# Starting the second layer of a feed-forward stage ten ticks sooner, with seven PSUM banks for the first layer's opening chunks

## The diff under test

The second layer follows 54 ticks behind the first instead of 64. The first 42 chunks of the first layer go round seven PSUM banks (0 to 6) instead of three, and their taps round eight buffers of 384 numbers instead of four; the eight buffers lie where the second layer's weights will go, so the load of these weights moves from the start of the stage to tick 45, behind the 42nd SiLU. ScalarE makes the first tap of these chunks three ticks ahead. From chunk 42 on, three banks and four buffers are used as before, since banks 0 to 3 then belong to the second layer.

```diff
-LAG = 2
+LAG = 54
 W1T = HC * NP
-FT = HC * (NP + LAG)
+FT = HC * NP + LAG
 TAIL = 12
 
+NF1 = 42
+W1_BANK = [(4, 5, 6, 0, 1, 2, 3)[f % 7] if f < NF1 else 4 + f % 3 for f in range(W1T)]
+W1_PREV = [max((g for g in range(max(f - 8, 0), f) if W1_BANK[g] == W1_BANK[f]), default=None) for f in range(W1T)]
+
+
+TAP_AT = [max(f - 3, 0) if f < NF1 else f for f in range(W1T)]
+
+
+def cv_prev(f):
+
+    if f < NF1:
+        return f - 8 if f >= 8 else None
+    return f - 4 if f >= NF1 + 4 else None
+
+
 
 def y_done(p, tt):
 
-    return HC * (p + LAG) + (HC * tt + HC - 1) // NTT[p]
+    return HC * p + LAG + (HC * tt + HC - 1) // NTT[p]
...
-    cv, _ = alloc("cv", [128, 4, 384], F32, at=xv_off)
+    cv4, _ = alloc("cv4", [128, 4, 384], F32, at=xv_off)
+    cv8, _ = alloc("cv8", [128, 8, 384], F32, at=gate_off + 16384)
...
+    def cv(f, n):
+        return cv8[:, f % 8, 0:n] if f < NF1 else cv4[:, f % 4, 0:n]
...
-                if tick == NS + 1:
+                if tick == F0 + NF1 + 3:
                     E.wait_ge(s_mm, steps_done(NS))
+                    E.wait_ge(s_silu, NF1)
                     E.dma_start(out=m2_t[:].bitcast(BF16), in_=m2_d).then_inc(s_m2l, 16)
...
-                if 0 <= f < W1T:
-                    hc, n = f % HC, PER[f // HC]
-                    E.wait_ge(s_w1, f + 1)
-                    if f == 0:
-                        E.wait_ge(s_x1b, NV)
-                        E.wait_ge(s_x1s, 16 * (NV - NSTART))
-                        E.wait_ge(s_wsc, 1)
-                    if f >= 4:
-                        E.wait_ge(s_silu, f - 3)
-                    E.activation(cv[:, f % 4, 0:n], ps[:, 4 + f % 3, 0:n], AF.Copy, scale=cw[:, 3 * hc:3 * hc + 1]).then_inc(s_tap, 1)
+                for i in range(max(f, 0), min(f + 4, W1T)):
+                    if TAP_AT[i] == f:
+                        hc, n = i % HC, PER[i // HC]
+                        E.wait_ge(s_w1, i + 1)
+                        if i == 0:
+                            E.wait_ge(s_x1b, NV)
+                            E.wait_ge(s_x1s, 16 * (NV - NSTART))
+                            E.wait_ge(s_wsc, 1)
+                        if cv_prev(i) is not None:
+                            E.wait_ge(s_silu, cv_prev(i) + 1)
+                        E.activation(cv(i, n), ps[:, W1_BANK[i], 0:n], AF.Copy, scale=cw[:, 3 * hc:3 * hc + 1]).then_inc(s_tap, 1)
...
-                    if f >= 3:
-                        E.wait_ge(s_st2, f - 2)
+                    if W1_PREV[f] is not None:
+                        E.wait_ge(s_st2, W1_PREV[f] + 1)
+                    elif W1_BANK[f] < 4:
+                        E.wait_ge(s_ev, NPS - 1 + W1_BANK[f] // 2)
                     for kc in range(DC):
-                        mm = E.matmul(ps[:, 4 + f % 3, 0:w], m1_t[:, hc, 128 * kc:128 * kc + 128], k3w[p % 2][:, kc, 0:w],
+                        mm = E.matmul(ps[:, W1_BANK[f], 0:w], m1_t[:, hc, 128 * kc:128 * kc + 128], k3w[p % 2][:, kc, 0:w],
                                       start=(kc == 0), stop=(kc == DC - 1))
...
-                p, hc = divmod(f, HC)
-                p -= LAG
+                p, hc = divmod(f - LAG, HC)
...
                             if y == 0:
                                 E.wait_ge(s_ev, NPS)
+                                E.wait_ge(s_st2, NF1)
                                 E.wait_ge(s_m2l, 16)
```

More of the change, by code:

```diff
@@ L673, in _ @@
                     E.wait_ge(s_tap, f + 1)
-                    E.scalar_tensor_tensor(cv[:, f % 4, 0:n], ps[:, 4 + f % 3, 1:n + 1], cw[:, 3 * hc + 1:3 * hc + 2], cv[:, f % 4, 0:n],
+                    E.scalar_tensor_tensor(cv(f, n), ps[:, W1_BANK[f], 1:n + 1], cw[:, 3 * hc + 1:3 * hc + 2], cv(f, n),
                                            ALU.mult, ALU.add).then_inc(s_st1, 1)
@@ L694, in _ @@
                     E.wait_ge(s_st1, i + 1)
-                    E.scalar_tensor_tensor(cv[:, i % 4, 0:n], ps[:, 4 + i % 3, 2:n + 2], cw[:, 3 * hc + 2:3 * hc + 3], cv[:, i % 4, 0:n],
+                    E.scalar_tensor_tensor(cv(i, n), ps[:, W1_BANK[i], 2:n + 2], cw[:, 3 * hc + 2:3 * hc + 3], cv(i, n),
                                            ALU.mult, ALU.add).then_inc(s_st2, 1)
@@ L932, in _ @@
                             E.wait_ge(s_add, ADDS[-1])
-                    E.activation(hs[p % 3][:, hc, 0:n], cv[:, i % 4, 0:n], AF.Silu, bias=convb[:, hc:hc + 1]).then_inc(s_silu, 1)
+                    E.activation(hs[p % 3][:, hc, 0:n], cv(i, n), AF.Silu, bias=convb[:, hc:hc + 1]).then_inc(s_silu, 1)
                 c = ABS_AT.get(tick)
```

## The program it belongs to

```python
# mixing: 9 shifts (0, +-1, +-4, +-16, +-32), one 1024x1024 gate matrix each
v     = x @ value_W.T
gates = sigmoid(x @ gate_W.T).reshape(B, L, 9, D)
out   = layernorm(sum(stacked_shifts_of(v) * gates, axis=2))
x     = x + layernorm(out)
# feed-forward, D = 1024, hidden 4096
h = act_quant(x) @ weight_quant(w1).T        # first layer, weights -1, 0, 1
h = silu(depthwise_conv1d(h, conv_w, conv_b))   # 3 taps along the tokens
y = act_quant(h) @ weight_quant(w2).T        # second layer; act_quant needs max |h| of a token
x = x + layernorm(y)
```

## Where the time went without the edit

| | before |
|---|---|
| time, median of 3 runs | 2190.77 us (2186.06 to 2195.72) |
| the profiled execution's own time | 2187.14 us |
| its span on the slowest core (core 6) | 2185.6 us |
| spans of the 8 cores | 2165.5 to 2185.6 us |
| TensorE busy | 2046.0 us (94%) |
| VectorE busy | 1515.7 us (69%) |
| ScalarE busy | 1152.4 us (53%) |

### One profiled run, no edit

The page is one execution under the profiler, slowest core; times in us unless marked ns, Lnnn a source line. Parts: engine busy times, 40 slices in busy tenths (PEclk is TensorE's granted clock), DMA queues, the critical chain, the costliest instruction groups (busy, mean ns, idle before and its releaser), DMA issues.

```text
span 2185.6 us, 34652 instructions; the slowest of 8 cores (2165.5 to 2185.6 us)
## 1 busy us (share of the span) xinstructions
PE 2046.0 (94%) x10358; PEld 996.0 (46%) x10466; DVE 1515.7 (69%) x2199; ACT 1152.4 (53%) x1599; POOL 515.1 (24%) x856
## 2 busy tenths in 40 slices
PE   5998998999999999999998556999999999999998
PEld 2443443444444444444444223555555555555653
DVE  3246553677745777457766889879879789788782
ACT  2222323777655788789954765444444444444420
POOL 2000000556514552035420442010010101101111
PEclk9999999999999999999999999999999999999999
DMA  9798999999998899999976222022110120111122
GB/s 208 191 226 212 244 235 269 330 325 326 333 281 280 284 313 322 293 329 307 322 237 207 75 73 69 20 54 53 41 55 22 53 57 37 54 50 39 40 64 72
DMA packets 169106, 382.53 MB, mean 175 GB/s; under 512 B 71542, under 2 KB 80070, under 8 KB 162264
## 3 DMA queue, kind: packets, MB, share of 16 engines
q1 hardware_dynamic: 134456, 273.31, 41.6%
q10 hardware_dynamic: 32592, 86.03, 10.5%
q0 software_dynamic: 1872, 20.97, 6.1%
HBM read 300.43 MB, written 86.02 MB: 177 GB/s over the span
## 4 chain that ended last, share of the span: by engine, by line
PE 76%; DMA 9%; DVE 6%; issue 5%; ACT 2%; SPq 2%; POOL 1%; DVEq 0%; ACTq 0%; POOLq 0%
PE ps L1077 36%; PE ps L1130 18%; PE ps L1092 16%; DMA vr<-v_dram 6%; PE ps L1063 4%; DVE cv L695 2%; SPq L395 1%; DMA gate_t<-gate_prep 1%; DVE hs L823 1%; DVE cv L674 1%; DMA v_dram<-gr 1%; DMA gate_t<-gw_dram 1%; ACT cv L919 1%; DMA gate_t<-value_prep 1%; DVE mt L785 0%
## 5 line engine op out<-in xcount | busy, mean ns | idle before, releaser
L1077 PE MATMUL ps<-gate_t,x1T 128*128 128x512 bf16 x4512 | 996.0, 380 | 19.3 <-DMA gate_t<-gate_prep 7.0
L1077 PEld LDWEIGHTS ps<-gate_t,x1T 128*128 128x128 bf16 x4608 | 451.6, 98 | 561.6 <-issue 23.9
L1092 PE MATMUL ps<-k3w,m_t 128*128 128x386 bf16 (+1 forms) x2816 | 509.9, 325 | 69.8 <-DVE cv L695 69.2
L1130 PE MATMUL ps<-m_t,hs 128*128 128x512 fp8e4 x2048 | 489.3, 379 | 0.0
L892 ACT ACTIVATE gr<-ps 128x1024 bf16<-128x1024 f32 x288 | 291.1, 1016 | 343.8 <-PE ps L1077 266.0
L919 ACT ACTIVATE cv<-ps,cw_s 128x384 f32<-128x384 f32 (+1 forms) x352 | 200.4, 569 | 432.9 <-PE ps L1092 432.9
L1092 PEld LDWEIGHTS ps<-k3w,m_t 128*128 128x128 fp8e4 x2816 | 271.9, 98 | 296.8 <-issue 108.4
L669 DVE TENSOR_TENSOR pr<-gr,vr 128x1024 bf16<-128x1024 bf16 x256 | 176.4, 689 | 262.3 <-ACT gr L892 217.5
L674 DVE SCALAR_TENSOR_TENSOR cv<-ps,cw_s,cv 128x384 f32<-128x384 f32 (+1 forms) x352 | 210.8, 599 | 147.7 <-ACT cv L919 146.4
L1130 PEld LDWEIGHTS ps<-m_t,hs 128*128 128x128 bf16 x2048 | 200.0, 98 | 205.5
L689 DVE TENSOR_TENSOR acc<-acc,pr 128x1024 f32<-128x1024 f32 x224 | 272.7, 1217 | 0.0
(11 more groups left out here) (107 smaller groups left out, 1437.6 us busy)
## 6 DMA issues: line engine op xcount, KB each, us to landing
vr<-v_dram SPq DMA_DIRECT2D x259, 256.0 KB, 9.5
wf<-w_prep SPq DMA_DIRECT2D x128, 512.0 KB, 11.0
gate_t<-gw_dram SPq DMA_DIRECT2D x27, 2048.0 KB, 12.9
gate_t<-gate_prep POOLq DMA_DIRECT2D x9, 2048.0 KB, 19.3
gw_dram<-gate_t ACTq DMA_DIRECT2D x9, 2048.0 KB, 16.3
xt<-x_tm SPq DMA_DIRECT2D x32, 512.0 KB, 6.9
x_dram<-acc ACTq DMA_DIRECT2D x32, 512.0 KB, 8.0
xt<-x_dram SPq DMA_DIRECT2D x32, 512.0 KB, 3.7
```

Source lines behind the costliest of these rows:

```text
L1077: mm = E.matmul(ps[:, u + h, :], x1T[:, t % 9, kc, :], gate_t[:, unit % 2, kc, 512 * h:512 * h + 512], start=(kc == 0), stop=(kc == DC - 1))
L1092: mm = E.matmul(ps[:, 4 + f % 3, 0:w], m1_t[:, hc, 128 * kc:128 * kc + 128], k3w[p % 2][:, kc, 0:w], start=(kc == 0), stop=(kc == DC - 1))
L1130: mm = E.matmul(ps[:, u + h, :], hs[p % 3][:, kc, 128 * tt:128 * tt + 128], m2_t[:, kc, 512 * h:512 * h + 512], start=(kc == 0), stop=(kc ...
```

## On the chip

New time over old: 0.9936, so faster.

The changed kernel takes 0.9936 of the time before, with a 95% interval of 0.9921 to 0.9951: about 14 us faster. The medians of 19 runs each are 2182.06 and 2197.07 us; the ratio leaves out runs in which a whole die showed a lower clock. The profiled execution took 2177.62 us.

The account below looks back on a forecast made before the run. It took TensorE to bound the kernel once both layers run, so only its waste in the opening counted. From 2191 us: 14 off for the lag, 2 back for VectorE, 11 off for banks and taps, giving 2168 us, range 2157 to 2181.

Parts of the forecast that it names:

- what VectorE takes back in the second part: Ticks after the second layer's start: VectorE needs 2.9 us each, TensorE about 2.7, taking back some 2 us.
- the banks and early taps: First 100 us of the opening: fewer VectorE waits, at most 18 us of idling to win, counted as 11 us.
- The lag takes 27 us off the opening: Opening: the second layer can start after about 9 of 17 full VectorE ticks, near 1326 instead of 1353 us.
- 13 us go to the ten chunks of the first layer: After the earlier start: ten first-layer chunks, 8 matmuls of about 0.16 us each, still to do, leaving 14 us.
- the steady part and the end stay as they are: After the opening: TensorE, busy 497 of 500 us, bounds the kernel and its total work is unchanged; no change counted.
- the 18 us of VectorE's idling: First 100 us of the opening, VectorE busy only 82%: the most that banks and early taps could remove.
- TensorE waits at the transposes of the maxima in tick 39: Opening: the maxima's transposes make TensorE wait for VectorE again, one reason for counting 11 us; no own size.
- The late weight load lands in time: Second layer's weights: loaded some ten ticks, over 25 us, before use, expected in time; some 35 us late gives 2203 us.
- The opening starts near 1193 us: Kernel before: the first layer runs alone from about 1193 to 1353 us.

## Afterwards

### Why the prediction was too fast

The prediction was 2168 us, 23 us less than before, and at least 10 us faster at the upper end of its range; the measured gain is 14 us by the ratio of the times and 12.8 us in the feed-forward stage. **The kernel is faster because TensorE's second layer starts 35.5 us earlier after the first layer's start (138.5 us instead of 174.0; this stretch is the opening), and it is no faster than that because the shorter lag makes the rest of the stage, the second part, 22.7 us longer (844.1 instead of 821.4 us). Two terms of the sum failed: what VectorE takes back in the second part, put at 2 us, was 9.7 us, and the banks and early taps, put at 11 us, brought 7.8 us.** A tick is one chunk of the first layer. Point by point:

- *The lag takes 27 us off the opening.* Right: with the lag of 54 ticks alone, three banks and no early taps, the opening fell by 27.7 us.
- *Of that, 13 us go to the ten chunks of the first layer that are still to be made.* Right: ten more ticks carry both layers, at 2.60 us a tick, and ten fewer carry the second layer alone, at 1.30 us a tick, which is 13.0 us more in the second part.
- *VectorE's full ticks take back some 2 us more, and the steady part and the end stay as they are.* This is the step that failed most. What VectorE takes back is 9.7 us (22.7 - 13.0), and 22.1 - 13.0 = 9.1 us with the lag alone. On core 0 the trace shows where. The first eight ticks of the second layer take 24.2 us instead of 8 x 2.60, 3.4 us more, with VectorE busy throughout (23.80 of 23.80 us from 1321.2 us on), since it still has the last tiles' normalizing beside the quantizing; this is the stretch that the 2 us were meant for. After it TensorE waits more often for a bank, from 1400 us on 19 times instead of ten. Eight of the new waits, the first at 1390.1 us and then one a period, show as 0.41 us, but the tick around such a wait takes 3.17 instead of 2.60 us, 8 x 0.57 = 4.6 us together. The last period, of 256 tokens, takes 1.1 us longer, and the last 0.6 us lie in two single ticks. These 6.3 us of the steady part and the end the prediction put at nothing.
- *Why the steady part waits more* is read from the trace and was not tried apart from the lag. Moving the second layer by ten ticks moves the ends of its token tiles by ten ticks too, and VectorE's statistics of a finished tile (two instructions of 0.69 us) now fall among the quantizing instructions twice in a period instead of once:

```profile
1471.66 1.75 DVE L843 TENSOR_TENSOR hs<-hs,ps 128x1536 int16<-128x1536 bf16 x1
1473.32 0.69 DVE L624 BATCH_NORM_STATS2 st<-ps 128x6 f32<-128x512 f32 x1
...
1475.80 1.47 PE L1115 MATMUL ps<-k3w,m_t 128*128 128x386 bf16 x8 [0.41 <-DVE cv L715]
...
1561.53 1.47 PE L1115 MATMUL ps<-k3w,m_t 128*128 128x386 bf16 x8 [0.41 <-DVE cv L715]
```

  These are lines of the changed kernel (start, duration; idle before). The waits of 0.41 us recur every 86 us, once a period. In the kernel before, the same statistics stand ahead of the first quantizing instruction, and no wait follows:

```profile
1469.59 0.69 DVE L604 BATCH_NORM_STATS2 st<-ps 128x6 f32<-128x512 f32 x1
...
1473.61 1.75 DVE L823 TENSOR_TENSOR hs<-hs,ps 128x1536 int16<-128x1536 bf16 x1
```

- *The banks and early taps bring 11 us.* Too high by 3 to 4 us: on top of the shorter lag they took 7.8 us off the opening (35.5 - 27.7), and with the old lag put back they brought 7.4 us in the stage. The prediction named what would keep some of the 18 us of VectorE's idling, among it that TensorE waits at the transposes of the maxima in tick 39, and gave it too little weight. With the first period's transposes set behind chunk 42 and its broadcast of the scales behind chunk 44 in TensorE's list, the opening was 7.2 us shorter still (131.3 us). Chunks 40 to 43 had banks to go to by 1267.3 us but stood in program order behind a wait of 10.7 us, which ended at 1270.0 us.
- *The early taps* were counted together with the banks. Making each first tap in its own tick cost 6.2 us (opening 144.7 us, against 146.4 us with the shorter lag and three banks), so the seven banks and eight buffers alone hardly help. VectorE's waits for first taps show why: 22.0 us with three banks, 21.1 us with seven, and 3.6 us with the early taps as well. The wait was less for a bank than for ScalarE's place in the order. The Trainium skill, "PSUM — Partial Sum Buffer", section "Engine vs sequencer instructions", says that the queues of ScalarE, VectorE and GpSimd are strict first-in, first-out; the trace agrees, with a square of the normalizing that ran on ScalarE at 1274.22 us, behind a tap that had been held up for 5.37 us.
- *The late weight load lands in time.* Right: it was issued at 1284.05 us and landed 14.7 us later, the second layer began at 1321.2 us, and TensorE shows no wait for a DMA there.
- *The opening starts near 1193 us.* In the trace of the kernel before the first layer starts at 1179.0 us on the slowest core; no term of the sum hangs on it.

The sum as it should have been, in the stage: 27.7 off the opening by the lag and 7.8 by the banks and taps, then 13.0 for ten ticks of work and 9.7 for VectorE, leaves 12.8 us, where the prediction had 27, 11, 13 and 2 and so 23 us.

### What to carry to other kernels

Starting a second stage sooner gains only the idle time of the bounding engine that it removes, so price the ticks that move, and then look at what the new phase puts side by side on the engine that is nearly full. Letting producer and helper run ahead pays up to the first instruction in their lists that needs the consumer's latest result: put the work that can run ahead before that wait, as moving a few instructions here took another 7.2 us off the stage. More buffers alone brought 1.7 us, while issuing the middle step ahead on top of them, on the engine between, brought 6.2 us.

### What the runs showed of the hardware

TensorE stood idle for 10.7 us up to 1270.0 us and for 11.3 us up to 1288.6 us. Over 1265 to 1295 us its granted clock was 0.63 of full speed, a mean between the two levels of 1.2 and 2.4 GHz, where it was 0.97 in the 82 us ahead. The three chunks (24 matmuls) behind the second wait took 6.32 us, where three chunks take 3.9 us in the steady part (1.30 us each), so the work behind the stall ran slower too. What that cost is not shown, and it is not peculiar to the stall: the kernel before has the same longest matmul record, 528 ns against a median of 327, and over its opening core 0 was granted 0.90 and core 6 0.95, with openings of 175.0 and 174.4 us. The Trainium skill, "TensorE: Matmul & The Clock Gate", section "What's actually happening", says that the slow clock is the default and activity releases it; the trace agrees, as the clock is 1.00 from 1320 us on, where the second layer has begun.
